# Grouping TensorE's work within a slot: f32 matmuls first, then six f16 matmuls, then the second maximum

## The diff under test

In every slot the probability product moves from between the two f16 halves to a place ahead of the first maximum, and the second maximum from between the halves to behind them. The number and the shapes of the instructions stay the same, and so do the waits that each carries; the other engines' programs are untouched.

```diff
                     for s in range(SLOTS):
                         if s in SCORE_AT:
                             score(SCORE_AT[s])
+                        if s in VALUES_AT:
+                            values(VALUES_AT[s])
                         if MAX_AT[s]:
                             maximum(MAX_AT[s][0])
                         mlp(s, 0)
-                        if s in VALUES_AT:
-                            values(VALUES_AT[s])
+                        mlp(s, 1)
                         if len(MAX_AT[s]) > 1:
                             maximum(MAX_AT[s][1])
-                        mlp(s, 1)
                         if s in TURN_MAX_AT:
                             turn_max(TURN_MAX_AT[s])
```

## The computation

```python
xn = _layernorm(x, axis=-1)
# attention
scores = jnp.einsum('brgtd,bgsd->brgts', qg, k) / jnp.sqrt(jnp.float32(HD))
scores = jnp.where(causal, scores + bias, -jnp.inf)
attn = jax.nn.softmax(scores, axis=-1)
out = jnp.einsum('brgts,bgsd->brgtd', attn, v) ; out @ Wo + bo
# feed-forward
gate = jnp.einsum('th,nh->tn', xt, Wg)
up = jnp.einsum('th,nh->tn', xt, Wu)
gelu = jnp.tanh(0.7978845608028654 * (gate + 0.044715 * gate ** 3)) * gate * 0.5 + gate * 0.5
out = jnp.einsum('tn,hn->th', gelu * up, Wd)
x = x + attention(xn) + feed_forward(xn)
```

## Baseline

| what | value |
|---|---|
| time, median of 3 runs | 1851.26 us (1844.19 to 1851.6) |
| the profiled execution | span 1858.9 us |
| TensorE matmul busy | 1758.1 us, 95% |
| VectorE busy | 1468.6 us, 79% |
| ScalarE busy | 998.6 us, 54% |
| GpSimd busy | 980.1 us, 53% |
| 500 to 1000 us: TensorE / VectorE busy | 487.70 / 395.37 us, granted clock 0.99 |

### Profiler output for the unedited kernel

One profiled execution on the slowest core, in us unless ns is written; L12 is line 12 of the kernel. 1 busy time (PEld: TensorE's weight loads), 2 busy tenths in 40 slices (PEclk: granted clock), 3 DMA queues, 4 the chain that ended last, 5 costly groups with the idle time before them and its releaser, 6 DMA issues. The chain is left out here.

```text
span 1858.9 us, 32744 instructions
## 1 busy us (share of the span) xinstructions
PE 1758.1 (95%) x8528; PEld 964.3 (52%) x8528; DVE 1468.6 (79%) x2619; ACT 998.6 (54%) x1722; POOL 980.1 (53%) x785
## 2 busy tenths in 40 slices
PE   4989999999999999999999999999999999999948
PEld 3755555455545555555545554555545554555536
DVE  6878787787868787787868786887868786878848
ACT  2435556464646566464646555564646565564620
POOL 4126556374636556374636465463736464563717
PEclk9999999999999999999999999999999999999979
DMA  6860210202020201202020202102020202002073
GB/s 194 223 153 14 63 25 26 60 20 64 24 61 15 71 17 37 53 16 64 24 66 19 64 15 55 35 16 68 21 66 24 59 16 70 20 20 68 16 196 134
DMA packets 113476, 105.53 MB, mean 57 GB/s; under 512 B 61873, under 2 KB 81329, under 8 KB 111457
## 3 DMA queue, kind: packets, MB, share of 16 engines
q1 hardware_dynamic: 113248, 102.93, 21.2%
HBM read 68.03 MB, written 22.02 MB: 48 GB/s over the span
## 5 line engine op out<-in xcount | busy, mean ns | idle before, releaser
L1269 POOL TENSOR_TENSOR plo<-p,phi 128x512 fp32r<-128x512 f32 (+1 forms) x576 | 710.0, 1237 | 358.7 <-ACT phi L1109 357.0
L1103 ACT ACTIVATE p<-score_ps 128x512 f32<-128x512 f32 (+1 forms) x576 | 328.2, 570 | 382.3 <-DVE score_ps L1188 197.6
L1109 ACT ACTIVATE phi<-p 128x512 fp32r<-128x512 f32 (+1 forms) x576 | 350.2, 608 | 15.2
L1276 POOL TENSOR_TENSOR il<-prod,ih 128x512 f16<-128x512 f32 x128 | 155.4, 1214 | 381.4 <-DVE ih L1175 342.9
L1053 PE MATMUL o_ps<-phi,vst 128*96 128x512 f32 (+3 forms) x640 | 328.1, 529 | 0.0
L1036 PE MATMUL score_ps<-qst,kst 128*128 128x512 f32 (+3 forms) x640 | 318.9, 515 | 0.0
L1202 DVE TENSOR_REDUCE mxp<-max_ps 128x1 f32<-128x512 f32 (+2 forms) x320 | 202.1, 632 | 81.8 <-PE max_ps L1011 43.0
L1181 DVE TENSOR_TENSOR acc<-down_ps,acc 128x512 f32<-128x512 f32 x256 | 174.7, 683 | 74.0 <-PE down_ps L985 72.1
L1053 PE MATMUL o_ps<-plo,vst 128*96 128x512 f32 (+3 forms) x640 | 221.3, 362 | 0.0
L1202 DVE TENSOR_REDUCE mxp<-turn_ps 128x1 f32<-128x512 f32 (+3 forms) x320 | 184.8, 578 | 30.4 <-PE turn_ps L1014 18.5
L998 PE MATMUL gate_ps<-xh,wh 128*128 128x512 f16 x512 | 203.8, 398 | 0.7
(11 more groups left out here) (158 smaller groups left out, 2828.4 us busy)
## 6 DMA issues: line engine op xcount, KB each, us to landing
qst<-q_parts SPq DMA_DIRECT2D x204, 64.0 KB
kst<-k_parts SPq DMA_DIRECT2D x48, 256.0 KB, 4.4
o<-oraw SPq DMA_DIRECT2D x192, 64.0 KB, 2.0
vst<-v_parts SPq DMA_DIRECT2D x17, 512.0 KB, 6.0
q_parts<-o SPq DMA_DIRECT2D x24, 256.0 KB, 3.4
raw<-L_ffn_gate_W_packed_dram SPq DMA_DIRECT2D x18, 256.0 KB, 2.8
raw<-n_L_ffn_up_W_packed_dram SPq DMA_DIRECT2D x18, 256.0 KB, 3.6
raw<-L_ffn_down_W_packed_dram SPq DMA_DIRECT2D x18, 256.0 KB, 4.2
```

What stands on the lines that cost most here:

```text
L1103: nc.scalar.activation(p32[n % PR][:, 0:cols], score_ps[:, 0:cols], ACT.Exp).then_inc(exp_done, 1)
L1109: nc.scalar.activation(phi[n % PP][:, 0:cols], p32[n % PR][:, 0:cols], ACT.Copy).then_inc(phi_done, 1)
L1269: nc.gpsimd.tensor_tensor(plo[n % PP][:, 0:cols], p32[n % PR][:, 0:cols], phi[n % PP][:, 0:cols].bitcast(F32), ALU.subtract).then_inc(plo_ ...
L1276: nc.gpsimd.tensor_tensor(il[w % 2][:, a, :], prod[a][:], ih[w % 2][:, a, :], ALU.subtract).then_inc(il_done, 1)
```

## Forecast, written ahead of the run

The prediction took TensorE, busy 95% of the span, as the bound; +8 us for waits at the turns and -3 for merging f32 blocks gave about 1856 us, no change by the bound, range 1840 to 1876.

## On the chip

The edit cost 1.1% of the run time.

| | before | after |
|---|---|---|
| median of the timed runs | 1851.43 us (1844.19 to 1855.3, 4 runs) | 1870.24 us (1867.14 to 1873.15, 4 runs) |
| ratio | | 1.0107, 95% interval 1.0081 to 1.0133 |
| span of the profiled execution | 1858.9 us | 1865.3 us |

The kernel is slower by 19 us, 1.1%. The two profiled spans lie only 6 us apart. What hides the difference is the granted clock, 0.980 of full speed over the execution before and 0.991 after. The loop's body holds two heads, so between turns of slot 3 every other head holds a restart of the loop. In the profiled executions those seven heads took 105.2 to 107.2 us before, at a granted clock of 0.97 or 0.98, and 105.5 to 106.0 us after, at 1.00. The seven heads between them had the full clock in both, and there the loss shows: 101.1 us before and 102.8 after.

The account below looks back on a forecast made before the run.

Parts of the forecast that it names:

- TensorE sets the time: Whole kernel: TensorE is busy 95% of the span, so only type-change costs and waits opened or closed matter.
- Merging the f32 blocks: Slots with score and product: joining two f32 blocks saves 0 to 0.01 us in each of 768, 0 to 8 us.
- The second maximum, late, makes the turns wait: Second maximum comes 0.65 us later, delaying reduction, causal mask and exponential: 0.25 us at two turns in 16 heads, +8 us.
- The early product finds its operands: Product comes a half slot earlier but belongs to a block three slots old, so it should not wait for operands.
- path to a slower result: Turns slip in full and the early product waits for the output copy: +16 and +10, 1877 us; slower had chance 0.31.
- the part with the turns: In the slower case, the second maximum's slip passes in full, 0.5 us at two turns a head: +16 us.
- the copy's: In the slower case, the early product waits 0.2 us for the output copy three times a head: +10 us.

## Review

### Why the prediction was right in its mechanism and too low in its size

**The main cause.** The change makes the kernel slower because maxima reach VectorE later, and VectorE's fixed order hands the delay on: to the turn matmuls of slots 7, 15 and 26 (TensorE turns the maxima of a quarter of the tokens in the score's bank), which wait for the exponential, and to a maximum in slot 3, which waits until VectorE has read its bank. TensorE's waits at the turns rose from 14.7 to 29.4 us, and a new wait of about 0.45 us stands in each of 16 heads. One head without a restart of the loop takes 102.77 us instead of 101.10. With all f32 work ahead of the six f16 matmuls, but no maximum late, a head took 101.09 us and the kernel 1847.85 us, against 1851 before: the late maxima are the cause, not the grouping.

**TensorE sets the time.** Right. Every wait that it gained is found in the time of a head.

**Merging the f32 blocks brings 0 to 8 us.** Right, and in the net it brought nothing. In 16 slots with regrouped products and no maximum the time was 33.78 us before and after. Small amounts lie beneath. Intervals between f16 matmuls fell from 0.223 to 0.218 us in the mean, which is worth up to 0.02 us in each of 36 merged slots, some 0.5 us a head. Against that, f32 matmuls of 128 to 384 columns cost some 0.06 us more where they stand behind a short one (two masked maxima in a row: 0.71 us instead of 0.65 that the single blocks add up to), and the early product waits for the output copy, as told below.

**The second maximum, late, makes the turns wait: 0.25 us at two turns of each head, 8 us in all.** The mechanism was right; this is the term that was mis-sized. The last f16 matmul ahead of the turn and the next one behind it moved apart by 0.27 us at slot 7, 0.32 at slot 15 and 0.5 at slot 26, about 1.1 us a head or 17 us. The step counted two turns where three waited longer, and the turn of slot 26 lost the most. That one was not the second maximum's doing alone: moved alone, it lengthened the recorded wait there by 0.23 us.

**Left out: the first maximum slips too.** The prediction followed only the second maximum. The product ahead of it puts the first 0.45 us later in every slot from 9 on. With the product moved alone the kernel took 1860.86 us, 0.46% above before (interval 0.25 to 0.66%). A head lost 0.50 us, and the wait at the turn of slot 26 rose from 0.44 to 0.92 us.

**Left out: the bank in slot 3.** In slots 0 to 3 there are two maxima a slot and two banks. The prediction looked for waits at the turns alone. The second maximum moved alone brought this wait and lost 1.50 us a head; the kernel took 1873.14 us.

**The early product finds its operands.** Right for the probabilities: no wait of the product for them shows. Wrong for the place it writes to, which the forecast had put at nothing. The prediction's path to a slower result had the product wait 0.2 us three times a head until the last output was copied away, and the profile after has this wait, which the profile before has not:

```profile
PEld o_ps L1053 <- ACT oraw L1119: 12.9, 48, 0.3
```

These are TensorE's weight loads for the product, three in each head. They cost less than they show. With the product moved alone, the three slots that hold them, 13, 21 and 33, grew by 0.11, 0.05 and 0.18 us by the distances of their last f16 matmuls, some 0.3 us a head or 5 us.

**The sum.** Forecast was 1856 us, and a change within 0.5% had the largest chance; measured was 1870.24, in the range of 1840 to 1876 but 1.1% slower, an outcome that had a chance of 0.31. Of the path to a slower result, 1877 us, the part with the turns came in full (16 forecast, 17 found), the copy's came by half (10 forecast, some 5 found), and the bank's 7 us were not in the prediction at all. Against these stand the some 8 us that the merging gave back. That the time lies well inside the range is in part luck: with the granted clock equal the loss was 24 us, as told next, and 5 of these were forecast.

**What stays open.** 1.67 us a head would be 27 us, and 19 were measured. Part of it is the granted clock: 13 of the runs of the kernel before had a mean clock of 0.987 to 0.989, near the changed kernel's 0.987 to 0.991, and their median is 1846.4 us, 24 us below 1870.24. The profiled executions show where the clock is lost: the heads with a restart of the loop ran at 0.97 or 0.98 of the full clock in seven of seven cases before and in none of seven after. Whether the change has to do with this or the executions merely fell so can't be told: a second kernel with the same order on TensorE (only GpSimd's normalisation came later) had 0.985 to 0.988 in its runs and lost clock at four of seven restarts.

### What to carry to other kernels

Before work of a saturated engine is regrouped, ask of each piece that comes later who takes it, in which fixed order, and what stands behind it there; half a microsecond of delay in a few of 48 slots was the whole loss. Grouping by type was free when nothing that another engine waits for was pushed back, and it brought nothing either. And to shift a GpSimd operation out of the way doesn't free the time if the next one is ready to take its place.

### What the runs showed of the hardware

Some small VectorE operations are held while GpSimd works. The two steps of the negated maxima, 4 elements a partition, SBUF to SBUF, took 0.17 and 0.16 us at 852 us, where GpSimd was idle. At the turn of slot 26 the first took 0.68 us and ended at 904.00, beside the end of GpSimd's plo at 903.98; the second took 1.20 us from 904.04 and ended at 905.24, beside GpSimd's end at 905.22. The reduction just before them, also SBUF to SBUF and small, was not held: 0.17 us at 903.12, while GpSimd worked. When GpSimd had another operation in that place, VectorE's ended with that one (601.38 and 601.36 us). The Trainium skill, page "SBUF — State Buffer", section "SBUF: two separate sides", has the rule: a VectorE operation with two SBUF inputs, or in a 2-port mode, and a GpSimd operation share a port pair that is "an exclusive lock, not a bandwidth split". The trace agrees for the second step, which has two SBUF inputs: it started behind a GpSimd operation and ended 0.02 us after it.

The granted clock fell at the restart of the loop in some executions and not in others. The stretch from 538 to 545 us, which follows a gap of 2.67 us in TensorE's work before and of 2.41 after, reads (us, busy of each engine, granted clock, DMA share, GB/s), before:

```profile
538.00:545.00 7.00, 7.00 (x25) 3.15 (x24) 2.71 (x8) 1.75 (x2) 0.00 (x0) 0.58 0.92 185
```

and after:

```profile
538.00:545.00 7.00, 6.74 (x35) 3.48 (x36) 4.29 (x11) 2.66 (x3) 0.00 (x0) 1.00 0.94 190
```

The same 7 us held 25 matmuls at a mean of 0.58 of the full clock and 35 at the full 2.4 GHz. For most of them the clock before was at its lower level, 1.2 GHz: f16 matmuls started 0.43 us apart, at full clock 0.22. Over whole executions of the kernel before, a mean clock of 0.987 to 0.989 went with 1844 to 1849 us and one of 0.978 to 0.979 with 1858 to 1861 us.
